# Where the first two blocks of a graph network take their rows, and the order of the first block's matmuls

### Which function is being tuned?

```python
def layer0(x, ef, src, dst):                     # x 625x256, ef 20625x256
    e = relu(ef @ We1 + be1) @ We2 + be2         # 256 -> 512 -> 256, per edge
    msg = relu(x[src] + e)
    out_h = segment_sum(msg, dst, 625)           # dst is sorted
    return relu(((1 + eps) * x + out_h) @ Wn1 + bn1) @ Wn2 + bn2
```

### What does the change do?

Blocks 0 and 1 gather from x itself, and GpSimd adds be2 to the gathered rows (`bias_rows`); from block 2 on the gather waits for the table. VectorE makes the flag ahead of x + be2, which moves behind the first block's `hl_chunk`s. SyncE issues block 2's load and be2 ahead of x, and block 3's load and the first attribute loads ahead of the table's store. GpSimd makes its constants ahead of `lo(1)`, and ScalarE issues its small loads first. The first block's hidden layer runs the high-by-high pass over all four banks, then the other two passes bank by bank (`first_pass`).

```diff
-WARM_START, WARM_DRAIN, WARM_EDGE = 15, 12, 40
+WARM_START, WARM_DRAIN, WARM_EDGE = 14, 12, 40
+DIRECT = 2
 # SyncE
             sp.dma_start(we2_raw[:, :, :], rows(We2, D)).then_inc(s_we2, 16)
+            load0(2, 1, 0)
+            sp.dma_start(be2b[:, :], be2.partition_broadcast(P)).then_inc(s_be2, 16)
             sp.dma_start(xn[:, :, :], x.rearrange("(t p) d -> p t d", p=NP)).then_inc(s_x, 16)
-            sp.dma_start(be2b[:, :], be2.partition_broadcast(P)).then_inc(s_x, 16)
-
-            sp.wait_ge(xb2_ready, NT)
-            sp.dma_start(xtab.rearrange("(t p) d -> p t d", p=NP), xb2[:, :, :]).then_inc(s_xtab, 16)
-            load0(2, 1, 0)
             load0(3, 1, 1)
             load_attr(0, 0, 0)
             load_attr(1, 0, 1)
+            sp.wait_ge(xb2_ready, NT)
+            sp.dma_start(xtab.rearrange("(t p) d -> p t d", p=NP), xb2[:, :, :]).then_inc(s_xtab, 16)
 # GpSimd
+            def bias_rows(b, q):
+                pool.wait_ge(gathered[0][q], all_gathered(b, b // 2))
+                rows_in = xg[:, q, :, 0:D]
+                nc.gpsimd.tensor_tensor(rows_in, rows_in, be2b[:, :].rearrange("p (o d) -> p o d", o=1).broadcast_to([P, TPB, D]),
+                                        ALU.add).then_inc(biased, 1)
             def step0(b, half, q):
-                gather(0, b, xtab, D)
-                if not isinstance(b, int) or b + 2 < NBLK:
+                if b == DIRECT:
+                    pool.wait_ge(s_xtab, 16)
+                gather(0, b, x if b < DIRECT else xtab, D)
+                if b + 2 < NBLK:
                     lo(b + 2, q)
+                if b == 0:
+                    pool.wait_ge(s_be2, 16)
+                if b < DIRECT:
+                    bias_rows(b, q)
                 attr_lo(b, q)
-            pool.wait_ge(L[0]["lo_done"], 1)
-            lo(1, 1)
...
+            pool.wait_ge(L[0]["lo_done"], 1)
+            lo(1, 1)
             pool.wait_ge(s_src, 16)
-            pool.wait_ge(s_xtab, 16)
 # TensorE
+            def first_pass(m, x_part, w_part):
+                v = (xh, xl)[x_part]
+                for k in range(KD):
+                    mm = nc.tensor.matmul(bank[m][:, 0:BLK], we1[w_part][:, k, m * P:(m + 1) * P], v[:, 0, k, :],
+                                          start=(x_part + w_part + k == 0), stop=(x_part == 1 and k == KD - 1), skip_group_check=True)
+                return mm
             pe.wait_ge(prep, 1)
             keep_warm(WARM_START)
-            pe.wait_ge(hi_w, 1)
-            pe.wait_ge(lo_w, 1)
-            h_mm(0, 0, chunks=(0,))
             pe.wait_ge(prep, 2)
             nc.tensor.matmul(bank[6][:, 0:NBLK], ones1[0:1, :], first_f[0:1, :], start=True, stop=True).then_inc(base_ps, 1)
-            h_mm(0, 0, chunks=(1,))
-            pe.wait_ge(hi_w, 2)
-            pe.wait_ge(lo_w, 2)
-            h_mm(0, 0, chunks=(2,))
-            pe.wait_ge(prep, 11)
-            nc.tensor.matmul(bank[7][:, 0:1], ones_f[:, :], off[:, :], start=True, stop=True).then_inc(off_ps, 1)
-            h_mm(0, 0, chunks=(3,))
+            pe.wait_ge(L[0]["hi_done"], 1)
+            for m in range(KH):
+                pe.wait_ge(hi_w, m // 2 + 1)
+                first_pass(m, 0, 0)
+            for m in range(KH):
+                pe.wait_ge(lo_w, m // 2 + 1)
+                first_pass(m, 0, 1)
+                pe.wait_ge(L[0]["lo_done"], 1)
+                first_pass(m, 1, 0).then_inc(L[0]["h_mm"], 1)
+                if m == KH - 2:
+                    pe.wait_ge(prep, 11)
+                    nc.tensor.matmul(bank[7][:, 0:1], ones_f[:, :], off[:, :], start=True, stop=True).then_inc(off_ps, 1)
             pe.wait_ge(flag_ready, 1)
 # VectorE
+            dve.wait_ge(s_idx, 32)
+            p_step(nc.vector.tensor_copy(first_f[:, :], first_i[:, :]))
             dve.wait_ge(L[0]["hi_done"], 1)
             nc.vector.tensor_tensor(xl[:, 0, :, :], raw[:, 0, :, :], xh[:, 0, :, :].bitcast(F32), ALU.subtract).then_inc(L[0]["lo_done"], 1)
...
-            dve.wait_ge(s_idx, 32)
-            p_step(nc.vector.tensor_copy(first_f[:, :], first_i[:, :]))
...
-            dve.wait_ge(s_x, 32)
-            for t in range(NT):
-                nc.vector.tensor_tensor(xb2[:, t, :], xn[:, t, :], be2b[0:NP, :], ALU.add).then_inc(xb2_ready, 1)
             dve.wait_ge(off_ps, 1)
             nc.vector.tensor_scalar(off_i[:, :], bank[7][0:1, 0:1], 1.0, None, ALU.min).then_inc(flag_ready, 1)
...
                     dve.wait_ge(gathered[0][q], all_gathered(b, half))
+                    if isinstance(b, int) and b < DIRECT:
+                        dve.wait_ge(biased, b + 1)
...
             for m in range(KH):
                 hl_chunk(0, 0, m)
+            dve.wait_ge(s_be2, 16)
+            dve.wait_ge(s_x, 16)
+            for t in range(NT):
+                nc.vector.tensor_tensor(xb2[:, t, :], xn[:, t, :], be2b[0:NP, :], ALU.add).then_inc(xb2_ready, 1)
```

More of the change, by code:

```diff
@@ L209, in gnn_two_layers @@
         hi_w, lo_w = sem("hi_w"), sem("lo_w")
+        s_be2, biased = sem("s_be2"), sem("biased")
         xb2_ready, prep, base_ps, off_ps, flag_ready = sem("xb2_ready"), sem("prep"), sem("base_ps"), sem("off_ps"), sem("flag_ready")
@@ L429, in attr_hi @@
                 nc.scalar.activation(ex[:, q, 0, 0:w], er[:, q, 0:w], ACT.Copy).then_inc(e_hi, 1)
+            act.dma_start(be1c[:, :], be1).then_inc(s_small, 16)
+            act.dma_start(bn1c[:, :], bn1).then_inc(s_small, 16)
+            act.dma_start(epsp1[:, :], eps.partition_broadcast(P)).then_inc(s_small, 16)
             hi(0, 0, 0)
@@ L434, in _ @@
                 nc.scalar.activation(we1[0][:, :, cols], we1_raw[:, :, cols], ACT.Copy).then_inc(hi_w, 1)
-            act.dma_start(be1c[:, :], be1).then_inc(s_small, 16)
-            act.dma_start(bn1c[:, :], bn1).then_inc(s_small, 16)
-            act.dma_start(epsp1[:, :], eps.partition_broadcast(P)).then_inc(s_small, 16)
             hi(1, 0, 1)
```

### What does the profiler show before the change?

How to read it: one execution, slowest core, us unless ns; L and a number is a source line. 1 busy time by engine, 2 the same in 40 slices (tenths; PEclk the granted TensorE clock), 3 DMA queues, 4 the chain that set the end, 5 groups by cost and what they waited for, 6 DMA issues and landing times.

```text
span 832.1 us, 19750 instructions
## 1 busy us (share of the span) xinstructions
PE 790.1 (95%) x6908; PEld 721.9 (87%) x6908; DVE 638.2 (77%) x965; ACT 461.0 (55%) x721; POOL 503.7 (61%) x417
## 2 busy tenths in 40 slices
PE   6899999999999999999999999879999999999991
PEld 5789899989998999899988898669999999899990
DVE  5398776777677767776776666349999999999995
ACT  4377665666566566656665553225555555555541
POOL 3577766676667666766674641266777766677710
PEclk9999999999999999999999999999999999999996
DMA  4884433443444344334433222176776676666621
GB/s 155 259 233 144 129 108 111 139 120 102 124 139 117 104 126 139 113 99 135 139 117 94 62 82 75 48 205 201 212 215 201 205 211 203 192 205 214 209 59 33
DMA packets 63705, 120.16 MB, mean 144 GB/s; under 512 B 9979, under 2 KB 31589, under 8 KB 63670
## 3 DMA queue, kind: packets, MB, share of 16 engines
q0 software_dynamic: 20864, 63.89, 27.1%
q1 hardware_dynamic: 42374, 55.82, 21.3%
q10 hardware_dynamic: 432, 0.00, 0.0%
HBM read 106.50 MB, written 13.18 MB: 144 GB/s over the span
## 4 chain that ended last, share of the span: by engine, by line
PE 85%; DMA 5%; DVE 4%; issue 3%; POOL 1%; SPq 0%; ACT 0%; DVEq 0%; ACTq 0%; POOLq 0%
PE bank L598 26%; PE bank L582 13%; PE u_banks L582 12%; PE bank L790 12%; PE bank L566 6%; PE bank L758 4%; PE u_banks L777 3%; PE bank L760 2%; PE bank L762 2%; PE u_banks L778 2%; DMA xg<-ptab,src_all 2%; POOL xg L357 1%; DMA be2b<-in_be 1%; DMA xtab<-yn 1%; DMA xg<-xtab,src_all 1%
## 5 line engine op out<-in xcount | busy, mean ns | idle before, releaser
L357 POOL DMA_INDIRECT xg<-ptab,src_all x162 | 178.7, 1103 | 81.4 <-issue 41.6
L357 POOL DMA_INDIRECT xg<-xtab,src_all x162 | 177.3, 1094 | 55.5 <-issue 39.0
L598 PE MATMUL bank<-we_h,hh 128*128 128x256 f32 x648 | 182.5, 282 | 0.3 <-DVE mf_gate L943 0.3
L598 PE MATMUL bank<-we_h,hl 128*128 128x256 f32 x648 | 181.1, 280 | 0.0
L598 PE MATMUL bank<-we_l,hh 128*128 128x256 f32 x648 | 180.7, 279 | 0.0
L366 POOL TENSOR_TENSOR xl<-raw,xh 128x1024 fp32r<-128x1024 f32 (+1 forms) x40 | 94.6, 2364 | 120.7 <-ACT xh L421 120.7
L934 DVE TENSOR_TENSOR hl<-hf,hh 128x512 fp32r<-128x512 f32 (+1 forms) x164 | 115.4, 708 | 57.6 <-ACT hf L453 57.3
L459 ACT ACTIVATE mf_gate<-mf_gate 128x512 f32<-128x512 f32 x81 | 51.2, 632 | 138.8 <-DVE mf_gate L943 138.5
L598 PEld LDWEIGHTS bank<-we_h,hh 128*128 128x128 f32 x648 | 121.3, 187 | 2.8 <-issue 1.4
L598 PEld LDWEIGHTS bank<-we_l,hh 128*128 128x128 f32 x648 | 121.8, 188 | 2.0 <-issue 0.7
L598 PEld LDWEIGHTS bank<-we_h,hl 128*128 128x128 f32 x648 | 121.6, 188 | 0.0
(11 more groups left out here) (146 smaller groups left out, 2052.9 us busy)
## 6 DMA issues: line engine op xcount, KB each, us to landing
raw<-in_efT SPq DMA_DIRECT2D x40, 512.0 KB, 3.9
eparts<-ex SPq DMA_DIRECT2D x80, 128.0 KB
xh<-eparts SPq DMA_DIRECT2D x40, 256.0 KB
er<-in_eaT SPq DMA_DIRECT2D x80, 64.0 KB
xg<-xtab,src_all POOLq DMA_INDIRECT x162
xg<-ptab,src_all POOLq DMA_INDIRECT x162
wn<-in_Wn SPq DMA_DIRECT2D x2, 512.0 KB
ptab<-mf_gate SPq DMA_DIRECT2D x4, 250.0 KB
```

Source lines behind the costliest of these rows:

```text
L357: nc.gpsimd.indirect_dma_start(xg[:, q, t, 0:width], None, table, bass.IndirectOffsetOnAxis(ap=src_all[:, b * TPB + t:b * TPB + t + 1].bit ...
L598: mm = nc.tensor.matmul(bank[4 + c][:, (t % 2) * D:(t % 2 + 1) * D], v[:, q, k, t * P:(t + 1) * P], we2[w][:, k, :], start=(n == 0), stop= ...
```

### How fast was the old version?

| what | value |
|---|---|
| median of 3 runs | 832.01 us (831.04 to 835.13) |
| profiled execution, its own time | 833.9 us |
| its span | 832.1 us |
| TensorE busy | 790.1 us, 95% |
| VectorE busy | 638.2 us, 77% |
| ScalarE busy | 461.0 us, 55% |
| GpSimd busy | 503.7 us, 61% |
| GpSimd's subtraction of a block (L366), mean | 2364 ns |
| TensorE busy from 0 to 60 us | 8.00 of 8, 6.79 of 8, 0.82 of 4, 12.00 of 12, 5.88 of 9, 5.86 of 6.90, 12.10 of 12.10 |
| TensorE busy from 60 to 120 us | 59.70 of 60 |

### What did the forecast say?

The prediction took the be2 and table chain to bound the start, and TensorE's matmuls from 48.67 on. At most 9.9 us gained, less 1 to 2 us for GpSimd's adds, left 8.3 us: 823.7 us, range 820.5 to 829.

### What happened to the run time?

The kernel now needs 0.51% more time.

The changed kernel took 835.44 us (median of 6 runs, 834.39 to 838.82) against 831.52 us before, a ratio of 1.0051 with an interval of 1.0030 to 1.0072: slower by half a per cent. The forecast was 823.7 us.

What follows compares the result with a forecast made beforehand.

Steps and rivals of the forecast that it cites:

- a chain from be2 through the table and its gather bounds the start: Kernel start: be2's load, five adds, the table's store (8.85 us) and first gather (8.55 us) bind it, not TensorE.
- the flag comes earlier and block 1 starts at about 15.8: TensorE's start: without the adds ahead of the flag, block 1's first matmul comes at about 15.8 instead of 19.18.
- block 3 starts at 38.8 in place of 48.67: TensorE at block 3: 29.5 us of work shrinks to about 23 us, so it begins at most 9.9 us earlier.
- nothing behind it gives that back: After block 3's start: TensorE stays the bound at 11.82 us a block, so the gain of at most 9.9 us stays.
- GpSimd's adds cost 1 to 2 us: GpSimd, blocks 0 and 1: two 2.4 us adds wait for gathers, making block 4's subtraction some 1.6 us late.
- late gathers behind them are the strongest way to lose the gain: Gathers of blocks 0 and 1: loads moved ahead delay each some 5 us, the whole gain goes, 832 us; no separate chance.
- the 8.3 us forecast: Whole kernel: net gain, from at most 9.9 us at block 3 less 1 to 2 us for GpSimd's adds.

### Why was the prediction wrong?

The main cause: the change brought TensorE forward by 8.5 us, but not the transfers for block 4, which stand behind 17 loads of weights and biases, in SyncE's order and on the DMA engines. Block 4's edge load took 12.12 us to land, where such a load takes 3.9 us in the median, and the time was lost again in one wait of 8.9 us. With those 17 loads spread over later blocks (SyncE's steps 4 to 14 written out for it), the changed kernel took 826.35 us, 0.9924 of the kernel before; as it stood, it took 835.44 us, 1.0051 of it.

- *That a chain from be2 through the table and its gather bounds the start.* Right. The kernel before with the 17 loads out of the way took 831.37 us, 0.9999 of it as it stood (interval 0.9977 to 1.0020): there the table's chain still held block 2 to 34.75 us. Its block 4 began 1.8 us earlier in the profile (58.69 in place of 60.49), so the 17 loads had a small part in that start too.
- *That the flag comes earlier and block 1 starts at about 15.8.* Right in kind, 17.28: the idle time behind the flag fell from 3.36 to 0.38 us. The flag's sum came late, its matmul at 15.48 where the kernel before had it at 13.96.
- *That block 3 starts at 38.8 in place of 48.67.* Nearly: 40.19, or 8.5 us earlier where at most 9.9 were forecast.
- *That nothing behind it gives that back, as TensorE stays the bound.* This step failed. The load of block 4 was issued at 42.43, a little later than the 40.61 of before, and landed at 54.55. Before, it landed at about 51.4 and ScalarE came to it at 51.44: it had no slack, though no wait showed that. With the start faster, ScalarE was ready at 44.86 and waited 9.72 us. Block 4 started at 61.22, 0.7 us later than before. Behind so long a wait TensorE's granted clock stood at 0.54 for 5.9 us and the next 12 matmuls took 5.02 in place of 2.82 us, which makes the loss of 3.0 us that lasts to the end of the layer. The forecast followed the gathers and GpSimd, and never asked when SyncE's load for block 4 would be issued and land.
- *That GpSimd's adds cost 1 to 2 us, and that late gathers behind them are the strongest way to lose the gain.* The second add ended at 43.36, about where it was put (44.5). But without the adds the kernel took 834.81 us with the same wait, so their price does not show behind it. The gathers of blocks 0 and 1 were not late either: the adds began 6.7 and 7.6 us after the last gather of each was issued, where 8.55 us was the landing before. Crowded DMA engines did take the gain, but through the 17 loads and on block 4's load, not through the loads moved ahead and on the gathers; that its 832 us for losing the whole gain lies near the measured time is luck.

It is not one load. With block 4's edge load moved ahead of the 17, ScalarE went through it at 45.22 and then stood 10.42 us for the store of block 0's attributes, which SyncE still issued behind the 17; TensorE's wait stayed at 8.8 us. Only when the whole of SyncE's step was freed did a gain appear, smaller than the 8.3 us forecast: the changed kernel is then 5.0 us faster than the kernel before with the same move (826.35 to 831.37), as block 4's start is (53.63 to 58.69).

Three things stay open:

- How the loss divides between late issue and crowded DMA engines, as moving the 17 loads takes away both. An estimate from these figures: issued at 42.43 and landing in 3.9 us, block 4's load would have been there at 46.3, and ScalarE, ready at 44.86, would have waited 1.5 us in place of 9.7, so most of that wait is the slow landing. An earlier issue also did for this one load: sent at 28.32 or 28.40, in the two runs of the changed kernel that issued it ahead of the 17, it took 9.9 and 9.8 us to land and was still in time.
- What the clock's fall costs by itself. With filler matmuls in the wait the clock stayed at 1.00, but the load landed later in that run and the time was 837.13 us.
- Whether moving only SyncE's step for block 4 ahead of the 17 loads would have been enough. That was not tried.

### What carries over to other kernels?

An engine that becomes ready earlier meets transfers that used to be ready in time: for each load behind the change, ask when it is issued and when it lands, not only whether it was waited for before; a load that lands just when it is used shows no wait and has no slack. SyncE issued its DMAs in the order of its program, and 17 loads ahead of block 4's delayed its issue (42.43 against 28.40) and kept the DMA engines full while it was under way, so loads that are not needed for hundreds of microseconds belong behind the first steps of the loop and not ahead of them; here that order cost nothing measurable before the change (0.9999) and 1.3% after it (1.0051 against 0.9924). When one wait is taken away and another of the same length appears in its place, look for what the two share.

### What did the runs show of the hardware?

VectorE's five adds of x + be2 took 1.77 us alone and 6.20 us while GpSimd ran two operations on tensors in SBUF; two of the five took 2.62 and 2.65 us where the others took 0.42. The Trainium skill, "SBUF — State Buffer", section "Who interferes with whom", says that a VectorE instruction with two inputs in SBUF contends with a GpSimd instruction that reads SBUF, and that issue order decides which of the two blocks. The trace agrees: one of the two adds began at 21.29 behind GpSimd's subtraction, which ran from 20.95 to 23.63, and ended at 23.92; the other began at 23.84 behind GpSimd's add of be2, from 23.79 to 26.20, and ended at 26.49. So work put on GpSimd can also lengthen VectorE's instructions.

A wait inside SyncE's program holds back all that it issues after it. Block 2's load waits for its buffer until 9.8, so be2 and x behind it left at 10.41 and 11.05 in place of 4.42 and 3.92. The Trainium skill, "DMA: Bandwidth & Descriptors", section "Anatomy of one DMA — SWDGE (gpsimd) path", says that DMA engines do not wait on semaphores and that the wait is on the issuing sequencer; these times agree.
